# Filling a message queue on GpSimd instead of ScalarE in a fused graph network

## The diff under test

The fills leave ScalarE's program. GpSimd makes them with `tensor_scalar`. The first sixteen of the first layer stand behind its last gather of the relational layer, and those of each later layer behind the last fetch of the layer before. The seven with k >= 16 stand each just ahead of its own fetch. The count of the fills, their tiles and their values stay as they are.

```diff
@@ gpsimd
+            def queue_set(k):
+                gp.tensor_scalar(Q[k % QR][:, :], WEB[:, :], wt[:, TF + k:TF + k + 1], None, ALU.mult).then_inc(q_set, 1)
+
             def queue_rows(l, k):
                 row = bass.IndirectOffsetOnAxis(ap=srci[:, k:k + 1], axis=0)
                 if prefilled(k):
+                    if k >= QR:
+                        gp.wait_ge(z_made, l * TE + STEP[TF + k - QR] + 1)
+                        queue_set(k)
                     gp.wait_ge(q_set, SETS * l + sets(k))
...
+            gp.wait_ge(web_in, 16)
+            gp.wait_ge(m_made, TE)
+            gp.wait_ge(at_hi, NT)
+            gp.wait_ge(low_done, 3)
+            for k in range(QR):
+                queue_set(k)
             gp.wait_ge(beb_in, 16)
...
                 for k in range(TL):
                     queue_rows(l, k)
+                if l < NL2 - 1:
+                    gp.wait_ge(web_in, 16 * (l + 2))
+                    for k in range(QR):
+                        last = max(j for j in range(k, TL, QR))
+                        gp.wait_ge(z_made, l * TE + STEP[TF + last] + 1)
+                        queue_set(k)
@@ scalar
-            def queue_set(l, k):
-                if k == 0:
-                    act.wait_ge(web_in, 16 * (l + 1))
-                if k >= QR:
-                    act.wait_ge(z_made, l * TE + STEP[TF + k - QR] + 1)
-                nc.scalar.activation(Q[k % QR][:, :], WEB[:, :], ACT.Copy, scale=wt[:, TF + k:TF + k + 1])\
-                    .then_inc(q_set, 1)
...
-                if l == NL1 - 1:
-                    for k in range(SET_L1):
-                        queue_set(0, k)
...
-                if n < NT - 2:
-                    queue_set(0, SET_L1 + 2 * n)
-                    queue_set(0, SET_L1 + 2 * n + 1)
...
-                    if i in SET_AT:
-                        queue_set(l, SET_W2 + SET_AT.index(i))
-                    while k < TL and STEP[TF + k] - 14 <= i:
-                        queue_set(l, k)
-                        k += 2
...
-                if l < NL2 - 1:
-                    for k in range(SET_T):
-                        act.wait_ge(z_made, l * TE + STEP[TF + QR + k] + 1)
-                        queue_set(l + 1, k)
                 for n in range(3):
                     tr_high(GBANK[n], GT, n, TR_L2[l] + n + 1)
                 w_highs(13 + 2 * l)
-                if l < NL2 - 1:
-                    for k in range(SET_T, SET_G):
-                        queue_set(l + 1, k)
...
-                    if l < NL2 - 1 and i in (3, 5):
-                        queue_set(l + 1, SET_G + (i - 3) // 2)
...
-                    for k in range(SET_W1, SET_W2):
-                        queue_set(l + 1, k)
```

More of the change, by code:

```diff
@@ L57 @@
 LAG = 4
-SET_T, SET_G, SET_W1, SET_W2 = 5, 8, 10, 14
-SET_L1 = 8
-SET_AT = (3, 6)
 GBANK = (5, 6, 7, 3, 4)
@@ L1344, in _ @@
             for l in range(NL2):
-                k = QR
                 for i, t in enumerate(ORDER):
```

## The computation

```python
def _gine_layer(x, src, dst, edge_attr, eps, We, be, W1, b1, gamma, beta, W2, b2):
    e = edge_attr @ We + be                      # one weight per edge, one row We
    m = jax.nn.relu(x[src] + e)
    agg = jax.ops.segment_sum(m, dst, num_segments=x.shape[0])
    h = ((1.0 + eps) * x + agg) @ W1 + b1
    mu = jnp.mean(h, axis=0)
    var = jnp.mean(jnp.square(h - mu), axis=0)
    h = (h - mu) * jax.lax.rsqrt(var + BN_EPS) * gamma + beta
    h = jax.nn.relu(h)
    return jax.nn.relu(h @ W2 + b2)
...
x = _layernorm(x + _L0_gnn_ref(...))   # relational layer
x = _layernorm(x + _L1_gnn_ref(...))   # three mean layers
x = _layernorm(x + _L2_gnn_ref(...))   # the four GINE layers
x = _layernorm(x + _L3_gnn_ref(...))   # one mean layer
```

## Where the time went without the edit

| | before |
|---|---|
| median of 3 runs | 903.75 us (902.29 to 907.14) |
| the profiled execution's own time | 903.25 us |
| its span | 901.5 us |
| TensorE (PE) busy | 804.0 us, 89% |
| VectorE (DVE) busy | 705.3 us, 78% |
| ScalarE (ACT) busy | 541.2 us, 60% |
| GpSimd (POOL) busy | 276.4 us, 31% |
| the 92 fills on ScalarE (L1303) | 62.1 us, 0.714 each |
| chain that ended last | PE 66%, DVE 18%, ACT 9%; the fills 1% |

### One profiled run, no edit

The page is one execution under the profiler, slowest core; times in us unless marked ns, Lnnn a source line. Parts: engine busy times, 40 slices in busy tenths (PEclk is TensorE's granted clock), DMA queues, the critical chain, the costliest instruction groups (busy, mean ns, idle before and its releaser), DMA issues.

```text
span 901.5 us, 13364 instructions
## 1 busy us (share of the span) xinstructions
PE 804.0 (89%) x3565; PEld 602.1 (67%) x3565; DVE 705.3 (78%) x1261; ACT 541.2 (60%) x1024; POOL 276.4 (31%) x230
## 2 busy tenths in 40 slices
PE   2979888799879999978998989999999889999895
PEld 2657455377557768765676867777777766769674
DVE  8998744799875968896897778977779777897635
ACT  3268211566654422655797677877678776875646
POOL 3000377677000000036660066500864018620000
PEclk9889899999979899997999999999999999999998
DMA  5322266587262330417983199822997249851101
GB/s 118 105 81 93 75 196 193 168 275 223 98 223 102 127 127 1 139 50 176 198 202 110 51 218 207 215 93 61 222 210 181 82 116 204 203 127 47 47 3 55
DMA packets 61335, 122.22 MB, mean 136 GB/s; under 512 B 9096, under 2 KB 22698, under 8 KB 61269
## 3 DMA queue, kind: packets, MB, share of 16 engines
q0 software_dynamic: 22096, 52.18, 26.4%
q1 hardware_dynamic: 39173, 69.17, 24.4%
HBM read 105.60 MB, written 15.73 MB: 135 GB/s over the span
## 4 chain that ended last, share of the span: by engine, by line
PE 66%; DVE 18%; ACT 9%; issue 3%; DMA 3%; ACTq 0%; SPq 0%; DVEq 0%
PE ps L1050 15%; PE ps L706 11%; PE ps L1027 10%; PE ps L1089 6%; PE ps L1074 6%; PE ps L806 4%; PE ps L909 3%; PE ps L963 2%; DVE gathered_parts L1704 2%; PE ps L840 2%; PE ps L698 2%; ACT slot_recs L1151 2%; DVE w L1467 2%; ACT queued L1303 1%; DVE st L1746 1%
## 5 line engine op out<-in xcount | busy, mean ns | idle before, releaser
L678 POOL DMA_INDIRECT queued<-node_rows,srci x92 | 145.4, 1580 | 211.1 <-DMA node_rows<-work 154.5
L1050 PE MATMUL ps<-z_parts,onehot_dst 128*125 128x512 f32 x664 | 192.2, 401 | 4.6 <-DVE z_parts L1956 3.5
L1956 DVE SCALAR_TENSOR_TENSOR z_parts<-ps,z_parts 128x512 fp32r<-128x512 f32 x216 | 146.7, 688 | 40.6 <-ACT z_parts L1359 35.9
L706 PE MATMUL ps<-w,xT 128*125 128x512 f32 x660 | 171.8, 414 | 4.9 <-DVE w L1467 4.9
L1359 ACT ACTIVATE z_parts<-ps 128x512 fp32r<-128x512 f32 x216 | 127.7, 597 | 57.7 <-PE ps L1027 52.7
L706 PEld LDWEIGHTS ps<-w,xT 128*125 128x125 f32 x660 | 127.0, 196 | 37.1 <-issue 6.9
L1050 PEld LDWEIGHTS ps<-z_parts,onehot_dst 128*125 128x125 f32 x664 | 118.4, 186 | 46.7 <-issue 19.6
L1027 PE MATMUL ps<-x_parts,gather_lhs 128*128 x408 | 132.3, 406 | 6.6 <-DVE z_parts L1956 5.9
L1027 PEld LDWEIGHTS ps<-x_parts,gather_lhs 128*128 128x128 f32 x408 | 75.5, 190 | 33.0 <-issue 17.0
L1956 DVE SCALAR_TENSOR_TENSOR z_parts<-queued,z_parts 128x512 fp32r<-128x512 f32 x116 | 79.5, 685 | 7.9 <-ACT z_parts L1359 7.8
L672 POOL DMA_INDIRECT gathered<-rel_rows,rowi x75 | 75.5, 1007 | 29.1 <-issue 19.8
(11 more groups left out here) (285 smaller groups left out, 1136.1 us busy)
## 6 DMA issues: line engine op xcount, KB each, us to landing
w_stage<-in_weights SPq DMA_DIRECT2D x88, 256.0 KB, 3.8
onehot_dst<-onehot_rows SPq DMA_DIRECT2D x80, 250.0 KB, 4.9
onehot_rows<-onehot_dst SPq DMA_DIRECT2D x20, 250.0 KB, 2.2
gather_lhs<-edge_src_rows SPq DMA_DIRECT2D x8, 432.0 KB, 7.3
node_rows<-work SPq DMA_DIRECT2D x20, 160.0 KB, 1.9
queued<-node_rows,srci POOLq DMA_INDIRECT x116, 6.5
node_rows<-work SPq DMA_DIRECT2D x20, 90.0 KB, 2.0
rel_rows<-rel_rows_out SPq DMA_DIRECT2D x10, 160.0 KB, 1.9
```

The lines of the kernel that those rows point to most:

```text
L678: gp.indirect_dma_start(Q[k % QR][:, :], None, xb_d, row, compute_op=ALU.add)\
L706: mm = pe.matmul(ps[0:R, bank, :], lt[:, a, k, n * R:(n + 1) * R], w[:, b, k, :], start=first and k == 0 and (a, b) == THREE[0], stop=last ...
L1050: mm = pe.matmul(ps[0:R, d, :], S[:, j // SK % SR, j % SK, :], Z[:, g % ZR, a, :], start=False, stop=False, skip_group_check=True)
L1956: v.scalar_tensor_tensor(out=Z[:, g % ZR, LO, :], in0=of, scalar=0.0, in1=Z[:, g % ZR, HI, :].bitcast(F32), op0=ALU.max, op1=ALU.subtract) ...
```

## Expected

The prediction took TensorE to set the pace in the edge stage. From 903.75 us it subtracted 5.5 us for ScalarE's relief and added 8 us of costs (6 + 1 + 1), giving 906 us, 80% range 896 to 916.

## Measured

Run time went up by 1.6%.

The changed kernel takes 917.23 us in the median of 10 runs (913.77 to 926.23), the kernel before 903.58 us (898.01 to 908.52) beside it. The ratio is 1.0163, 95% interval 1.0122 to 1.0204: slower by 1.6%, 13.65 us by the medians. The profiled execution took 914.22 us, with a span of 912.5 us.

A forecast was written before the change was run, and what follows sets the result against it.

The forecast's parts named there:

- TensorE sets the pace in the stage, so ScalarE's relief is worth at most about 1 us per stretch: GINE edge stage: TensorE busy 59.89 of 61 us, so fills leaving ScalarE gain 0.8 us a layer, 3 us.
- Seven fills in the stage cost 0.3 us a layer, 1 us in all: Edge stage: seven GpSimd fills per layer hit VectorE operations on queued rows; VectorE has 8.7 us of room.
- A GpSimd fill takes near 1.1 us alone: Length of an undisturbed GpSimd operation, from a 125x512 addition taking 1.66 us beside VectorE; sixteen fills need 18 to 27 us.
- Sixteen fills between the layers delay VectorE and cost 2 us per boundary: Between layers: some eight VectorE operations wait up to 1.1 us each, partly absorbed; 6 us for three boundaries.
- VectorE and GpSimd take turns at SBUF: Wherever fills run on GpSimd: a VectorE operation with both inputs in SBUF took 1.66 us beside GpSimd, against 0.75.
- The first sixteen fills cost 1 us: Amid the first mean layer, ahead of the GINE layers: sixteen fills on GpSimd add 1 us.
- ScalarE freed is worth 5.5 us: Total gain: 3 us over four edge stages plus 2.4 us from casts starting 0.8 us sooner at three stage ends.

## Review

### Why the prediction was wrong

The forecast was 906 us, with a range of 896 to 916. The kernel took 917.23 us in the median.

**The main cause.** In the second half of each edge stage of the GINE layers, GpSimd became the slowest engine. There the other engines use up two queue tiles in about 3.7 us: in the kernel before, ScalarE began on six pairs in 3.57 to 3.69 us each in the mean of a layer. GpSimd fetched two in 1.54 + 0.99 us and two waits of 0.30 us, 3.1 us, and had time left. A fill of the edge stage adds 1.96 us in the mean and a hand-over of up to 0.46 us in place of one of the waits, and the pair takes 5.2 to 5.4 us. The fetches land 5.4 to 7.1 us ahead of their use when that begins. In the second layer this lead fell from 5.4 to 0.7 us over four pairs and was gone with the next, so ScalarE, VectorE and then TensorE wait for landings. The four second halves grew from 131.5 to 146.1 us; the kernel went from 903.58 to 917.23 us. With the seven fills of the stage put back on ScalarE and the other sixteen left on GpSimd it took 902.71 us; with only the seven on GpSimd 919.91 us. With every fill on ScalarE and GpSimd merely kept busy by two memsets ahead of those fetches, it took 930.2 us; with all fills on GpSimd but the seven cut to a quarter of their width, 899.11 us.

**TensorE sets the pace in the stage, so ScalarE's relief is worth at most about 1 us per stretch.** The pace is right for the kernel before (TensorE busy for 32.76 of 32.90 us in the second half). The 0.8 us a layer that the forecast counted for it, 3 us in all, did not come: with all fills off ScalarE and the seven narrowed, the four edge stages took 274.9 us, and 273.3 before. And the pace also had to be held against the engine that takes the work; this step was missing.

**Seven fills in the stage cost 0.3 us a layer, 1 us in all.** This is the step that failed. It priced only VectorE's waits at SBUF, against VectorE's idle time. It never added up GpSimd's own two fetches and a fill and set the sum beside the time in which a pair is used up. The measured cost is 3.65 us a layer (14.6 / 4). The size of the fill matters too. With the forecast's own 1.1 us for a fill, the pair would have been 3.1 + 1.1 = 4.2 us before any hand-over, longer than 3.7. But with the narrowed fills the pairs took 4.0 to 4.2 us and the four second halves 133.0 us, hardly more than the 131.5 before, because the lead outlasted the shortfall. So the comparison with 1.1 us would have warned of a shortfall; that it would have given the loss is not shown. The runs show the loss with fills of 1.96 us in the mean, and none with 0.83.

**A GpSimd fill takes near 1.1 us alone.** Too small. It was derived from an addition of 125x512 whose record overlaps VectorE's. The fill measured 1.55 us at least (1.56 in one case where VectorE did nothing beside it), 1.96 us in the mean in the stage and 2.65 at most, in a record that begins 0.54 us before the one ahead of it ends. A fill of 128 columns took 0.65 us at least.

**Sixteen fills between the layers delay VectorE and cost 2 us per boundary.** This did not happen. Less the 0.8 us of ScalarE's relief, the forecast had each such stretch 1.2 us longer. The first went from 40.34 to 38.53 us and the second from 40.29 to 38.48, although the fills there took about 27 us, the top of the forecast's 18 to 27. The waits were overrated: not eight operations of VectorE that wait up to 1.1 us, but two of its 64 operations grew by over 0.2 us in each of these two stretches, by 0.3 us at most, and all of them together by 0.9 to 1.0 us. The third stretch went from 39.87 to 41.14 us, and it cannot be compared, because TensorE's granted clock was at its 1.2 GHz level for about 7 us of it:

```profile
709.00:716.00 7.00, 6.23 (x28) 5.60 (x26) 5.76 (x9) 4.50 (x9) 7.00 (x5) 0.52 0.20 57
```

The granted clock is the column of 0.52. A part of the gain at a boundary may only be given back from the late end of the stage before it, since with the seven back on ScalarE it was 1.1 us.

**VectorE and GpSimd take turns at SBUF.** They do disturb each other, but little. Ten of VectorE's 116 operations on queued tiles took over 0.75 us, where none had, and the group grew by 3.3 us in all (before, then after):

```profile
L1956 DVE SCALAR_TENSOR_TENSOR z_parts<-queued,z_parts x116: 679/682/740, 426.3 to 805.2; 128x512 fp32r<-128x512 f32 x116
```

```profile
L1940 DVE SCALAR_TENSOR_TENSOR z_parts<-queued,z_parts x116: 673/682/1119, 427.9 to 817.3; 128x512 fp32r<-128x512 f32 x116
```

The larger effect was probably on GpSimd, whose fills grew from 1.55 to 1.96 us in the stage. Without that the pair would still have been near 4.9 us, an estimate from the lengths and waits above. The Trainium skill, "SBUF — State Buffer", section "SBUF: two separate sides", says that a VectorE operation with two SBUF inputs and a GpSimd operation that reads SBUF exclude each other for a whole instruction, and it limits that case to GpSimd operations that read. The traces agree on the kinds: beside the fills VectorE's operation took up to 1119 ns, beside the memsets, which read nothing, 728 at most. They do not show an exclusion for the whole length of the records: in the changed kernel, between two layers, a fill ran from 602.23 to 603.78 us in 1.55 us, and VectorE's subtraction of two SBUF tiles that began at 602.74 took 0.72 us, against a median of 0.68.

**The first sixteen fills cost 1 us.** No cost is shown at the end of that stretch. From about their start to the first relu part of the GINE layers VectorE's program took 122.3, 120.4 and 120.8 us in the three traces with these fills on GpSimd, and 121.6, 120.0 and 121.8 us in the three with them on ScalarE.

**ScalarE freed is worth 5.5 us.** Supported in size, not proved, and not where it was counted. With all fills off ScalarE and the loop short enough, the kernel was 4.7 us faster (899.11 beside 903.82), but that run leaves three quarters of seven fills out. In its trace the three stretches between layers are 3.3 us shorter in all, against the 2.4 us counted there, and the edge stages no shorter; another 2.7 us lie behind the last stage, where there are no fills and the granted clock was 0.97 instead of 0.93. With the seven on ScalarE the gain was 0.7 us and within the noise.

That slower was the likeliest outcome of the forecast is luck: 6 of its 8 us of cost were put between the layers, where two of three stretches got shorter, and 1 us where 14.6 us arose.

### What to carry to other kernels

When work moves to an engine that looks idle, add up that engine's program per unit of work in the stretch where it lands, and compare it with the pace of the engine that consumes the result; here 31% busy over the kernel stood for a loop of 3.1 us out of every 3.7 in part of each edge stage. A queue hides such a deficit at first: divide its lead by the shortfall per unit to see how many units it lasts, and whether the stretch is over before that. Take the length of the moved operation from a record that nothing overlaps. Work put into a stretch where its engine has nothing else to do can be twice as slow as on the engine it left and cost nothing that shows: the sixteen fills took 1.7 us each on GpSimd and 0.714 us on ScalarE, and two of the three stretches got shorter.

### What the runs showed of the hardware

- Multiplying 128x512 float32 by a column took 1.55 us at least on GpSimd, 1.56 us with VectorE idle beside it, and 0.714 us in the mean on ScalarE; with 128 columns GpSimd took 0.65 us at least.
- GpSimd stood idle for 0.27 to 0.46 us between a fill and the fetch that waits for it, and for 0.30 us between two fetches.
- An indirect fetch that adds onto its tile held GpSimd for 1.54 us in most cases, a plain one for 0.99 us, with 128 rows each.
- Two memsets of 64x1024 ahead of a fetch took 1.99 us and left VectorE's operations on queue tiles at 728 ns or less; beside the fills, which read SBUF, these took up to 1119 ns.
